# Written-out attention steps, two buffers for the rows of two tiles, and routing sums moved behind the next step's values

## The edit

All attention steps are written out, with no loop. The rows of tiles 0 and 1 of a group go to a second pair of buffers (`tb_more`) in even steps, but for the last ones, so that a group's residuals of these two tiles overwrite rows two groups old. In steps 2 to 7, `ranks` and `place` of a group are done one step later, behind the second half of the values, in bank 2 instead of 1; only those of the last two groups stay at the end of their step. GpSimd scatters in the order 2, 3, 0, 1 and adds both first biases and makes the last first normalisation before the scatters.

```diff
-BANK_OF_RANKS = 1
+BANK_OF_RANKS = [1, 2]
...
+        tb_more = raw_8192[:, 2 * kbd_cols:2 * kbd_cols + 2 * ROW].rearrange("p (j n) -> p j n", j=2)
...
+        def slot_of(t, j):
+
+            return j + ST if j < 2 and t % 2 == 0 and t < NS - 1 else j
+
+        def rows_of(t, j):
+            i = slot_of(t, j)
+            return tb_more[:, i - ST, :] if i >= ST else tb[:, i, :]
...
+        def pipeline(step, end=NS + 1):
+            for t in range(-1, end):
+                step(t, min(max(t, 0) // SB, BATCH - 1), **has(t))
...
 # TensorE
                         wait_bank(pe, ("O", j), t, l)
+                        if 2 <= t < NS and BANK["O", j] == BANK_OF_RANKS[1]:
+                            pe.wait_ge(S["rank_done"], t + (NS + 1) * l)
...
+                    def ranks(s):
+
+                        pe.wait_ge(S["hot_ready"], s + NS * l)
+                        if s < t:
+                            pe.wait_ge(*unit_read(("V", 4 + BANK_OF_RANKS[1]), t, l))
+                        else:
+                            wait_bank(pe, "ranks", t, l)
...
                             values(1)
+                            if 2 <= t < NS:
+                                ranks(t - 1)
                         if o:
                             project_out(j)
...
-                    if o:
-                        ranks()
+                    if t >= NS - 1:
+                        ranks(t)
...
 # VectorE
-                        wait_apart(dve, tb_free[j], 16 * (l + 1) + 32 * (t - 1 + NS * l))
-                        dve.tensor_tensor(tb[:, j, 0:D], pW[BANK["O", j]][:, :], x_res[:, i, :], ALU.add
+                        dve.wait_ge(tb_free[slot_of(t, j)], freed(slot_of(t, j), t, l))
+                        dve.tensor_tensor(rows_of(t, j)[:, 0:D], pW[BANK["O", j]][:, :], x_res[:, i, :], ALU.add
...
+                        parts = [(0, ST, tb)] if slot_of(s, 0) == 0 else [(0, 2, tb_more), (2, ST, tb[:, 2:ST, :])]
...
+                        for a, b, rows in parts:
+                            dve.tensor_copy(rows[:, :, D + META:D + META + 1], v2[:, a:b].unsqueeze(2))
+                            dve.tensor_tensor(rows[:, :, D:D + 1], v2[:, a:b].unsqueeze(2), ew[:, a:b].unsqueeze(2), ALU.mult)
+                            last = dve.tensor_copy(rows[:, :, D + 1:D + 2].bitcast(U32), token[:, a:b].unsqueeze(2))
...
                             values(1)
+                            if 2 <= t < NS:
+                                place(t - 1)
...
-                    if o:
-                        place()
+                    if t >= NS - 1:
+                        place(t)
...
 # GpSimd
-                    if before:
-                        scatter(0)
                     if o:
                         add_bias(0)
+                        add_bias(1)
+                    if x:
+                        norm(t + 1, 3)
                     if before:
-                        scatter(1)
+                        scatter(2)
                     for j in range(ST):
                         if o:
                             norm2(j)
-                        if x and j == 0:
-                            norm(t + 1, 3)
-                        if o and j < ST - 1:
+                        if before and j == 0:
+                            scatter(3)
+                        if o and 1 <= j < ST - 1:
                             add_bias(j + 1)
-                        if before and j < 2:
-                            scatter(j + 2)
+                        if before and 1 <= j < 3:
+                            scatter(j - 1)
```

More of the change, by code:

```diff
@@ L272, in build @@
         mask_loaded = [sem(f"mask_loaded{i}") for i in range(2)]
-        tb_free = [sem(f"tb_free{i}") for i in range(ST)]
+        tb_free = [sem(f"tb_free{i}") for i in range(ST + 2)]
         up_loaded = [sem(f"up_loaded{i}") for i in range(E)]
@@ L282, in f32, with freed @@
             return ap.bitcast(F32)
-        SEGMENTS = [(-1, 0, 0), (0, 1, 0), (1, SB, 0), (SB, SB + 1, 1), (SB + 1, NS - 2, 1), (NS - 2, NS - 1, 1), (NS - 1, NS, 1), (NS, NS + 1, 1)]
-        POOL_SEGMENTS = ([(-1, 0, 0), (0, 1, 0), (1, 2, 0), (2, SB, 0)] + SEGMENTS[3:] + [(NS + 1, NS + 2, 1)])
+        def slot_of(t, j):
[3 more added lines that the diff above has]
+            return tb_more[:, i - ST, :] if i >= ST else tb[:, i, :]
+        def freed(i, t, l):
+            uses = [sum(slot_of(s, j) == i for s in range(1, end) for j in range(ST)) for end in (t, NS + 1)]
+            return 16 * (l + 1) + 32 * (uses[0] + uses[1] * l)
         def has(t):
@@ L346, in wait_bank @@
             static = isinstance(t, int)
-            n, back = UNITS.index(unit) if unit in UNITS else len(UNITS) + BANK_OF_RANKS, 0
+            n, back = UNITS.index(unit) if unit in UNITS else len(UNITS) + BANK_OF_RANKS[0], 0
             while True:
@@ L505, in step @@
                         sp.wait_ge(S["sc_ready"], TILES * (l + 1))
+                        for i in (ST, ST + 1):
+                            sp.wait_ge(tb_free[i], freed(i, NS + 1, l))
                         for e in range(4):
@@ L525, in load_down @@
                     sp.dma_start(piece(l, "down", e)[2], io[f"L{l}_down"][e]).then_inc(dn_loaded[e], 16)
-                pipeline(sp, step)
+                pipeline(step)
             def experts(l):
@@ L531, in experts @@
                 sp.wait_ge(S["rows_ready"], 3 * l + 1)
-                for i in range(ST):
-                    sp.wait_ge(tb_free[i], 16 * (l + 1) + 32 * (NS * (l + 1) - 1))
+                for i in range(ST + 2):
+                    sp.wait_ge(tb_free[i], freed(i, NS, l))
                 def row(j):
@@ L548, in load_tokens @@
                             for i in range(ST):
-                                sp.wait_ge(tb_free[i], 16 * (l + 1) + 32 * NS * (l + 1))
+                                sp.wait_ge(tb_free[i], freed(i, NS + 1, l))
                         if isinstance(j, int) and j == PHASE:
@@ L590, in _ @@
             for i in range(ST):
-                sp.wait_ge(tb_free[i], 16 * LAYERS + 32 * NS * LAYERS)
+                sp.wait_ge(tb_free[i], freed(i, NS + 1, LAYERS - 1))
         @block.tensor
@@ L689, in router @@
                         for k in range(KD):
-                            mm = pe.transpose(bank[:, k * P:(k + 1) * P], tb[:, j, ROW - D + k * P:ROW - D + (k + 1) * P], ident[:, :])
+                            mm = pe.transpose(bank[:, k * P:(k + 1) * P], rows_of(t, j)[:, ROW - D + k * P:ROW - D + (k + 1) * P], ident[:, :])
                         mm.then_inc(S["rt_ready"], 1)
@@ L734, in values @@
                             wait_bank(pe, unit, t, l)
-                            if h == 1 and BANK[unit] == BANK_OF_RANKS:
+                            if t == NS and BANK[unit] == BANK_OF_RANKS[0]:
                                 pe.wait_ge(S["rank_done"], t + (NS + 1) * l)
@@ L743, in values @@
                             mm.then_inc(S["ov_ready"], 1)
[L745 to L749, removed]
+                    def ranks(s):
[4 more added lines that the diff above has]
+                            wait_bank(pe, "ranks", t, l)
+                        pfx = pW[BANK_OF_RANKS[s < t]][:, 0:(ST + 1) * 2 * E]
                         pe.matmul(pfx[:, 0:ST * 2 * E], upper[:, :], hot[:, :, :, :].rearrange("p j k e -> p (j k e)"), start=True,
@@ L804, in step @@
                             tokens(t + 2, j)
-                    if o:
-                        ranks()
-                pipeline(pe, step)
+                    if t >= NS - 1:
+                        ranks(t)
+                pipeline(step)
             def experts(l):
@@ L1012, in norm2 @@
                         act.wait_ge(S["shift2_ready"], n + 1)
-                        act.activation(tb[:, j, ROW - D:ROW], tb[:, j, 0:D], ACT.Identity, bias=shift2[:, i:i + 1],
+                        act.activation(rows_of(t, j)[:, ROW - D:ROW], rows_of(t, j)[:, 0:D], ACT.Identity, bias=shift2[:, i:i + 1],
                                        scale=rstd2[:, i:i + 1]).then_inc(S["xn2_ready"], 1)
@@ L1069, in step @@
                                 probabilities(j)
+                            if t == NS - 1 and j == 1:
+                                for i in (ST, ST + 1):
+                                    act.wait_ge(tb_free[i], freed(i, NS + 1, l))
                             if isinstance(t, int) and t == NS - 1 and j in (1, 2):
@@ L1096, in step @@
                         high(l, 3)
-                pipeline(act, step)
+                pipeline(step)
             def high(l, i):
@@ L1284, in residual @@
                         dve.wait_ge(S["xb_done"], n + 1)
-                        wait_apart(dve, tb_free[j], 16 * (l + 1) + 32 * (t - 1 + NS * l))
-                        dve.tensor_tensor(tb[:, j, 0:D], pW[BANK["O", j]][:, :], x_res[:, i, :], ALU.add
+                        dve.wait_ge(tb_free[slot_of(t, j)], freed(slot_of(t, j), t, l))
```

(47 more changed lines are left out.)

## The computation

```python
x = x + xattn(layernorm(x), ctx, ctx, ...)        # layer 0
x = x + moe(layernorm(x), w_gate, w_fc, w_proj)
x = x + xattn(layernorm(x), ctx, ctx, mask, ...)  # layer 1
x = x + moe(layernorm(x), gate_w, Wu, Wv, Wo)

def moe(x, gate, ...):
    logits = x @ gate
    topv, topi = top_k(logits, 2)
    w = softmax(topv)
    ...          # the two experts' outputs, weighted by w
```

## Where the time went without the edit

| | |
|---|---|
| time, median of 3 runs | 1640.47 us (1636.8 to 1641.1) |
| the profiled execution: time, span | 1634.82 us, 1633.0 us |
| TensorE matmul, weight load (share of span) | 87%, 76% |
| VectorE | 69% |
| ScalarE | 46% |
| GpSimd | 41% |
| mean granted TensorE clock | 0.929 |

### One profiled run, no edit

One profiled execution on the slowest core, in us unless ns is written; L12 is line 12 of the kernel. 1 busy time (PEld: TensorE's weight loads), 2 busy tenths in 40 slices (PEclk: granted clock), 3 DMA queues, 4 the chain that ended last, 5 costly groups with the idle time before them and its releaser, 6 DMA issues.

```text
span 1633.0 us, 33994 instructions
## 1 busy us (share of the span) xinstructions
PE 1416.5 (87%) x9648; PEld 1241.7 (76%) x9649; DVE 1125.1 (69%) x2340; ACT 753.0 (46%) x1780; POOL 667.2 (41%) x834
## 2 busy tenths in 40 slices
PE   6699999888987699999976888899988975899996
PEld 4588777777876599999955777777777864899785
DVE  5877877777776665555556777778677775777664
ACT  3344444434433433333334676576576563333332
POOL 2233753553454422222231344365356345433233
PEclk9699999999987799999997899999999987999998
DMA  5121341332264667867751013133133136787885
GB/s 166 47 79 33 130 149 69 114 130 85 79 229 149 219 212 241 260 198 211 215 160 32 29 34 127 35 105 128 61 102 109 62 148 214 246 285 243 244 258 165
DMA packets 106024, 236.95 MB, mean 145 GB/s; under 512 B 20493, under 2 KB 20621, under 8 KB 105264
## 3 DMA queue, kind: packets, MB, share of 16 engines
q1 hardware_dynamic: 78832, 150.67, 30.9%
q0 software_dynamic: 27072, 84.77, 13.7%
HBM read 150.70 MB, written 100.56 MB: 154 GB/s over the span
## 4 chain that ended last, share of the span: by engine, by line
PE 50%; DVE 20%; issue 9%; DMA 8%; POOL 7%; ACT 6%; DVEq 1%; SPq 0%; POOLq 0%; ACTq 0%
PE pA L846 13%; PE pW L871 9%; PE pW L710 7%; PE pW L741 7%; DMA second_slots<-plain,slot_u 6%; PE pA L724 4%; PE pA L833 4%; DVE split L1314 3%; ACT plain L947 2%; DVE den L1273 2%; PE pW L669 2%; POOL rstd L1723 2%; DVE less_mx L1263 2%; POOL first_slots L1762 2%; DVE plain L1286 2%
## 5 line engine op out<-in xcount | busy, mean ns | idle before, releaser
L846 PEld LDWEIGHTS pA<-split 128*128 128x128 f32 x1872 | 246.4, 193 | 43.5 <-issue 33.3
L846 PE MATMUL pA<-split 128*128 x1872 | 256.3, 287 | 21.6 <-DVE split L1583 17.2
L669 PE MATMUL pW<-split 128*128 128x512 f32 x768 | 199.7, 411 | 10.6 <-DVE split L1324 10.6
L1583 DVE TENSOR_TENSOR split<-pA,split 128x512 fp32r<-128x512 f32 x156 | 107.6, 690 | 139.5 <-ACT split L1124 139.2
L871 PE MATMUL pW<-split 128*128 x702 | 200.8, 412 | 1.2 <-DVE split L1597 1.0
L710 PE MATMUL pW<-split 128*128 128x512 f32 x768 | 199.6, 410 | 1.4 <-DVE split L1298 1.4
L669 PEld LDWEIGHTS pW<-split 128*128 128x128 f32 x768 | 145.3, 196 | 45.1 <-DVE split L1324 12.1
L1721 POOL TENSOR_SCALAR veps<-mv 128x1 f32<-128x1 f32 x128 | 30.9, 242 | 363.6 <-DVE mv L1242 297.8
L1753 POOL TENSOR_TENSOR plain<-plain,rden 128x1232 f32<-128x1232 f32 x64 | 144.2, 2253 | 79.4 <-DVE rden L1278 79.1
L710 PEld LDWEIGHTS pW<-split 128*128 128x128 f32 x768 | 146.3, 197 | 31.6 <-DVE split L1298 1.8
L741 PE MATMUL pW<-split 103*128 103x256 f32 (+1 forms) x1152 | 158.6, 301 | 7.5 <-DVE split L1314 7.5
(11 more groups left out here) (164 smaller groups left out, 2456.2 us busy)
## 6 DMA issues: line engine op xcount, KB each, us to landing
plain<-first_slots SPq DMA_DIRECT2D x78, 264.0 KB
plain<-half_results SPq DMA_DIRECT2D x78, 260.0 KB
plain<-first_slots SPq DMA_DIRECT2D x78, 256.0 KB, 3.4
plain<-second_slots SPq DMA_DIRECT2D x78, 256.0 KB, 3.3
plain<-x SPq DMA_DIRECT2D x62, 256.0 KB, 3.0
plain<-x_after_layer SPq DMA_DIRECT2D x62, 256.0 KB, 2.9
raw<-L_up SPq DMA_DIRECT2D x16, 512.0 KB, 8.1
first_slots<-x SPq DMA_DIRECT2D x8, 520.0 KB, 5.7
```

Source lines behind the costliest of these rows:

```text
L669: mm = pe.matmul(bank[:, :], oT[a][:, k, j * P:(j + 1) * P], wo[b][:, k, :], start=(k == 0 and i == 0), stop=(k == KD - 1 and i == 2))
L846: mm = pe.matmul(bank, xgT[u % 2][a][:, k, :], w_up[l][b][:, bass.ds(e * (KD * HID) + k * HID, HID)], start=(k == 0 and i == 0), stop=(k = ...
L1583: dve.tensor_tensor(xgT[u % 2][1], pA[:, u % 2, :].rearrange("p (k n) -> p k n", k=KD), f32(xgT[u % 2][0]), ALU.subtract).then_inc(S["xg_l ...
```

## Expected

TensorE was taken to set the pace, busy 52.9 of a step's 59.7 us. Of 3.0 + 1.5 us of waits about 2.2 stay won in each of twelve steps, 26 us (1.6%), giving 1613 us, range 1588 to 1636.

## Timing with the edit

The kernel now needs 0.9% more time.

The changed kernel took 1652.09 us (median of 8 runs, 1643.34 to 1657.31), the kernel before 1636.84 us (8 runs). The ratio is 1.009, with a 95% interval of 1.0065 to 1.0115: 0.9% slower, where 1613 us was forecast. The profiled execution took 1656.09 us, its span is 1654.3 us, and the mean granted TensorE clock in it is 0.914.

A forecast was written before the change was run, and what follows sets the result against it.

The forecast's parts named there:

- The output projection's wait of 3.0 us per step: Attention steps 2 to 7: TensorE's output projection waits 3.0 us, in two pieces, for VectorE's low halves of the values.
- The wait for one more bank read: Attention steps: TensorE waits for one more read of a bank before the routing sums, a loss estimated at 0.5 us.
- The softmax wait of 1.5 us: Probability transposes: TensorE waits 1.5 us for VectorE's softmax, likely because VectorE waits 1.8 us for the second-row scatter.
- About 2.2 of these 4.5 us: Middle attention steps: of 3.0 + 1.5 us of waits, about 2.2 us stay won per step, 26 us over twelve.
- the sum: Twelve attention steps: waits of 3.0 + 1.5 us, less bank-read and VectorE costs, leave about 2.2 us each, 26 us.
- TensorE's busy time is given: Attention step: TensorE is busy 52.9 of 59.7 us, so only its 6.8 us of idle time can be won.
- Slower, near 1650 us: First residual: the placement delays it, normalisation and router; 0.8 us lost per step, near 1650 us; chance of slower 0.10.
- Writing out the steps is worth nothing: Attention loop: unrolling by itself priced at nothing, as only three steps of each layer were in a loop.

## Review

### Why the prediction was wrong

**What made the kernel slower.** GpSimd works its instructions off in order, and the change puts the two scatters of a tile in front of the second normalisation of tile 0, the one ahead of the router. In the step looked at (336.46 to 398.08 us of its profile), the variance for that normalisation is ready at 348.23; GpSimd issues the scatters from 348.56 to 350.91 and takes it at 350.99, 2.8 us late. ScalarE, which takes the second normalisation of tile 0 before the first one of the next group's tile 3, passes this on, and TensorE, which has to transpose that tile 3, stands still for 2.7 to 3.1 us in each of ten steps (steps 2 to 6 of both layers). At the same place the kernel before waited 0.8 to 2.6 us. Behind the stall looked at, TensorE's granted clock is 0.50 for 9.3 us. With nothing altered in the change but GpSimd's order, each scatter behind a second normalisation, the kernel took 1624.56 us instead of 1652.09, and 0.9920 of the time before instead of 1.009. That is more than the whole loss. Moving only the scatter of tile 2 took the stall to 0.56 us or less, but the kernel to no better than 1644.73 us, since GpSimd was then late for the tiles behind. Of the 31.3 us by which all scatters behind made the ten steps shorter, 14.6 are busy time of TensorE and 16.7 idle time.

The Trainium skill, "TensorE: Matmul & The Clock Gate", section "Architectural detail: the array is 16× 32×32, not 1× 128×128", says that VectorE and ScalarE take their queues strictly first in, first out, and GpSimd likewise per core of it. The trace agrees for GpSimd: an instruction of 0.24 us, the first of the normalisation, stood behind scatters for 2.8 us with its input ready. The Trainium skill, "DMA: Bandwidth & Descriptors", section "SWDGE vs HWDGE vs iDMA", says that a DMA issued from GpSimd has its descriptors computed by software on GpSimd. The trace agrees in that an indirect scatter keeps GpSimd busy for about a microsecond (0.97 to 1.08 us in the step looked at), while its rows landed 2.7 to 9.1 us after the issue.

Point by point:

- *The output projection's wait of 3.0 us per step goes, because the placement moves behind the values.* The wait went, and for this reason: all waits of the projection together fell from 10.6 to 0.1 us over the run, and with the sums and the placement put back a wait of 1.1 to 1.4 us per step returned. Its size was read wrongly. The stretch that gave 3.0 us, 339.7 to 399.4, touches two steps, and the 3.0 us are the wait at the start of each:

```profile
339.55 4.58 PE L669 MATMUL pW<-split 128*128 128x512 f32 x12 [1.49 <-DVE split L1324]
399.26 0.94 PE L669 MATMUL pW<-split 128*128 128x512 f32 x3 [1.47 <-DVE split L1324]
```

A step has at most one such wait, of 1.1 to 1.6 us, and the run has eight. The wait for one more bank read, estimated at 0.5 us, was 0.2 us.
- *The softmax wait of 1.5 us at the probability transposes goes, with the scatter that held a buffer.* It went from the step looked at, and VectorE's waits for scatters to leave a buffer fell from 26.0 to 1.7 us over the run. But the same transposes then waited 1.7 us for VectorE's low halves of the tile before: nothing was won there.
- *About 2.2 of these 4.5 us stay won in each of twelve steps, 26 us.* This is the step that failed, twice over. There was less to win: the sum takes 4.5 us in twelve steps, 54 us, and the kernel before has 10.6 us of projection waits and 11.3 us of softmax waits in the whole run. And what was removed was not won: the idle time of TensorE in steps 2 to 6 of both layers was 61.8 us before and 62.2 us after, as the wait for the second normalisation of tile 0 came in its place. The sum had prices for VectorE and TensorE, and none for GpSimd, although the diff reorders GpSimd's scatters and normalisations. (26 us off 1640.47 are 1614, not 1613; it matters little.)
- *TensorE's busy time is given.* It was not: the same matmuls took 548.3 instead of 531.6 us, with the granted clock at 0.93 and 0.92 instead of 0.97 and 0.96. These 16.7 us are nearly all of the 17.1 us that the ten steps lost.
- *Slower, near 1650 us, if the placement delays the first residual, the normalisation and the router behind it, 0.8 us per step.* That the time came near this figure is luck. The late normalisation was right, but the residual started only 0.6 us after the projection's end; the 2.8 us were GpSimd's scatters, and a step lost 1.7 us, nearly all of it through the clock. The placement has a share: the first normalisation of tile 3, behind which GpSimd scatters, got its input only at 346.59, right behind the placement. But with the placement left there, the reordered scatters alone made the kernel faster than before.
- *Writing out the steps is worth nothing.* Right: alone it measured 1.0009 (0.9988 to 1.0031).

**The part of the moved sums.** They do have a share in it: put back to the end of their step together with the placement, with GpSimd's order as in the change, the kernel took 1635.11 us. The delay is born where both meet: an order that puts the scatters in front of the second normalisation, and a placement behind which GpSimd comes to them late. The slots themselves were not what it waited for; they stood ready at 345.71, 2.8 us before the first scatter. With the scatters behind the normalisations, moved sums took 1624.56 and unmoved ones 1628.20 us, a small gain on four and six runs.

**What stays open.** In the one profile of the kernel before, the rest after step 6 of layer 1 took 344.1 us, and 352.4 us in that of the change. The rest behind step 6 of layer 0 did not differ (482.0 and 480.9 us up to layer 1's step 1). With the written-out steps alone the rest of layer 1 was 348.2 us, and in the profiles of all five variants of the change it was 350.9 to 353.5 us, whatever GpSimd's order and the place of the sums. So some 7 to 9 us against the kernel before, and 3 to 5 against the written-out steps alone, seem to come with what all of these share, the second buffers among it, and the fastest kernel has this loss too. These are single profiles, and the cause was not tried.

### What to carry to other kernels

When a diff reorders an engine that is not the bottleneck, price it like the bottleneck: list what short, urgent work stands behind long issues there, and at what moment its input is ready. Put work that is waited for only much later, such as a scatter to DRAM, right behind the urgent instruction, not in front of it. Before multiplying a wait by the number of steps, compare it with that wait's total over the run: a stretch that cuts two steps lists the same wait twice. A removed wait is won only if the engine's idle total falls; compare that total, and the busy time of the same matmuls, before crediting waits one by one.

### What the runs showed of the hardware

The same idle time of TensorE went with a lower clock when it lay in one longer wait per step. In the ten steps it was 61.8 us before and 62.2 us after, at a granted clock of 0.97 and 0.96 before and 0.93 and 0.92 after. In one step of the kernel before, the projection waited 1.5 us, and a stretch of 3.15 us behind it ran at a granted clock of 0.52; then the clock was full, also behind a wait of 1.46 us at 364.96:

```profile
339.55:342.70 3.15, 3.15 (x8) 2.50 (x9) 1.67 (x5) 0.13 (x1) 2.84 (x3) 0.52 0.66 254
342.70:391.70 49.00, 43.68 (x315) 37.55 (x313) 36.88 (x67) 25.30 (x44) 25.51 (x34) 1.00 0.33 114
```

In the change, a wait of 3.1 us was followed by 9.3 us at 0.50, nearly three times the stretch for twice the wait. The length of a wait alone does not settle it: a wait of 2.58 us in the kernel before (at 290.20) was followed by 3.3 us at 0.50, one of 2.68 us in the change (at 415.26) by 9.2 us at 0.50, and one of 3.13 us in the change (at 1074.87) by 8.1 us at full clock. What else decides is not shown here. In the kernel with all scatters behind, a wait of 0.52 us was followed by 5.9 us at 1.00:

```profile
344.10:350.00 5.90, 5.87 (x50) 5.11 (x50) 5.50 (x9) 3.02 (x4) 4.32 (x6) 1.00 0.84 314
```

The clock alone doesn't rank kernels, though: with the sums put back and the scatters ahead, the ten steps had the highest clock (0.99 and 0.97) and the fewest busy microseconds, 523.0, yet at 586.1 us they were longer than the 579.2 us of the fastest kernel, which had 45.5 us of idle time instead of 63.1.
